# Folding the first normalisation into the qkv weights of a fused transformer kernel

## The edit

The host also passes the source transposed, so xT is made from the raw source: ScalarE rounds it to its high part and GpSimd subtracts the low one. The mean is taken out of the weights in the set-up: each weight row is scaled by g1, and the g1-weighted column mean of the weights is subtracted. The reciprocal deviation of each token is applied to the products: for v as the scale of ScalarE's copy, for k in VectorE's bias operation, and for q, whose tokens lie along the free axis, by a VectorE product in PSUM with a row that goes to DRAM and comes back broadcast over the partitions. GpSimd makes the deviation from VectorE's statistics, in eight small operations of which the diff shows the first two and the last. `store_rstd` and `load_wide` are the way of the deviation to DRAM and back. The xhat transposes are gone, q comes first in step 0, and the second q feature stands behind the state on VectorE. src_sb, srcT_sb, xT and the deviations have two buffers. w2_raw and f2_raw share memory with w1_raw and w_scaled, and their loads come later. The qkv weights are loaded in two halves on two queues.

```diff
-def build(nc, src, qkv_w, out_w, w1, w2, fw1, fw2, cols_in, rows_in, const_in, out):
+def build(nc, src, src_t, qkv_w, out_w, w1, w2, fw1, fw2, cols_in, rows_in, const_in, out):
     src_rows = src.rearrange("s (p t) d -> (s p) (t d)", t=T)
     out_rows = out.rearrange("s (p t) d -> (s p) (t d)", t=T)
+    src_cols = src_t.rearrange("s p c n -> (s p) (c n)")
+    rstd_dram = nc.dram_tensor("rstd_dram", (S, N), F32, kind="Internal").ap()
...
+            qkv_chunks = qkv_w.rearrange("(c p) n -> p c n", p=P)
+            sp.dma_start(qkv_raw[:, 0], qkv_chunks[:, 0]).then_inc(s_wqkv, 16)
+            sp.dma_start(srcT_sb[:, 0], rows_of(src_cols, 0)).then_inc(s_srcT[0], 16)
             sp.dma_start(src_sb[:, 0], src_rows[0:P, :]).then_inc(s_src[0], 16)
+            sp.dma_start(rows_kv[:], rows_in[:, ROW_KV:ROW_KV + 2 * D].broadcast_to([P, 2 * D])).then_inc(s_rows_kv, 16)
             sp.dma_start(ident[:], const_in[:, 0:P]).then_inc(s_const, 16)
-            sp.dma_start(rows_kv[:], rows_in[:, ROW_KV:ROW_KV + 2 * D].broadcast_to([P, 2 * D])).then_inc(s_rows_kv, 16)
+            sp.wait_ge(s_wqkv, 32)
+            sp.wait_ge(s_src[0], 16)
             sp.dma_start(src_sb[:, 1], src_rows[P:2 * P, :]).then_inc(s_src[1], 16)
+            sp.dma_start(srcT_sb[:, 1], rows_of(src_cols, 1)).then_inc(s_srcT[1], 16)
+
...
+            store_rstd(0, 0)
+            load_wide(0, 0)
             sp.dma_start(row_out[:], rows_in[:, ROW_OUT:ROW_OUT + D].broadcast_to([P, D])).then_inc(s_rows_out, 16)
             sp.dma_start(mask[:], const_in[:, P:P + KW]).then_inc(s_mask, 16)
             sp.dma_start(out_raw[:], out_w.rearrange("(c p) n -> p c n", p=P)).then_inc(s_wout, 16)
             def attention_step(i, slot, more):
 
                 if more:
+                    sp.wait_ge(xl_done, 2 * (i + 1))
+                    sp.dma_start(srcT_sb[:, slot], rows_of(src_cols, i + 2)).then_inc(s_srcT[slot], 16)
+                if not isinstance(i, int) or i < S - 1:
+                    load_wide(i + 1, 1 - slot)
+                if more:
                     sp.wait_ge(srcb_done, i + 1)
-                    sp.wait_ge(xhat_done, T * i + T)
                     sp.dma_start(src_sb[:, slot], rows_of(src_rows, i + 2)).then_inc(s_src[slot], 16)
 
                 if exists(i, 1):
                     sp.wait_ge(x_done, 2 * i)
                     sp.dma_start(rows_of(x_dram, i - 1), x_sb[:]).then_inc(s_stored, 16)
-
+                if more:
+                    store_rstd(i + 2, slot)
+
+            store_rstd(1, 1)
             attention_step(0, 0, True)
             sp.dma_start(f1_raw[:], fw1.rearrange("(c p) n -> p c n", p=P)).then_inc(s_f1, 16)
...
+            def src_low(j, slot):
+
+                for c in range(C):
+                    pool.wait_ge(xh_done, 2 * j + c + 1)
+                    nc.gpsimd.tensor_tensor(xT[1][:, slot, c], srcT_sb[:, slot, c], xT[0][:, slot, c].bitcast(F32),
+                                            ALU.subtract).then_inc(xl_done, 1)
+
+            def src_scale(j, slot):
+
+                b = bn[LN_SRC]
+                pool.wait_ge(stats_done[LN_SRC], T * j + T)
+                nc.gpsimd.tensor_tensor(src_dif[:], b[:, :, 1], b[:, :, 4], ALU.subtract).then_inc(src_level, 1)
+                nc.gpsimd.tensor_tensor(src_m2[:], b[:, :, 2], b[:, :, 5], ALU.add).then_inc(src_level, 1)
...
+                nc.gpsimd.tensor_tensor(rstd_src[:, slot], src_var[:], half4[:], ALU.pow).then_inc(src_rstd_done, 1)
+
             def attention_step(i, slot):
-                scale(pool, LN_SRC, i + 2)
+                src_low(i + 1, 1 - slot)
+                src_scale(i + 2, slot)
                 add_bias(i + 1, 1 - slot)
 
-            scale(pool, LN_SRC, 0)
...
-            def norm_src(j, slot):
-                if exists(j, 1):
-                    act.wait_ge(xTp, 2 * j)
-                src_landed(act, j, slot)
-                normalise(LN_SRC, j, src_sb[:, slot], xhat)
-
-            def v_tile(i, t):
+            def src_high(j, slot):
+                landed(act, s_srcT, j, slot)
+                if exists(j, 2):
+                    act.wait_ge(q_mm, 2 * (j - 1))
+                for c in range(C):
+                    nc.scalar.activation(xT[0][:, slot, c], srcT_sb[:, slot, c], ACT.Copy).then_inc(xh_done, 1)
+
+            def v_tile(i, slot, t):
 
                 act.wait_ge(kv_mm, T * i + t + 1)
                 nc.scalar.activation(v_sb[:, t, :, 0:P],
                                      pKV[:, 1 - t % 2, D:2 * D].rearrange("p (c n) -> p c n", c=C),
-                                     ACT.Copy).then_inc(v_done, 1)
+                                     ACT.Identity, scale=rstd_src[:, slot, t:t + 1]).then_inc(v_done, 1)
 
...
-            norm_src(0, 0)
-            split(0, xTp, xh_done, xT)
-            v_tile(0, 0)
-            v_tile(0, 1)
-            act.wait_ge(xTp, 2)
-            src_landed(act, 1, 1)
-            normalise(LN_SRC, 1, src_sb[:, 1], xhat, (0, 1))
-            k_exp(0, 0)
-            v_tile(0, 2)
-            v_tile(0, 3)
-            k_exp(0, 1)
+            src_high(0, 0)
+            for n, (c, part) in enumerate(qkv_parts):
+                act.wait_ge(scaled, n + 1)
+                nc.scalar.activation(wqkv[0][:, c, part], w_scaled[:, c * 3 * D:(c + 1) * 3 * D][:, part],
+                                     ACT.Copy).then_inc(w_hi_done, 1)
+            kv_part(0, 0)
+            src_high(1, 1)
             act.wait_ge(bq_done, 2 * C)
             q_part(0)
-            normalise(LN_SRC, 1, src_sb[:, 1], xhat, (2, 3))
-            split(1, xTp, xh_done, xT)
 
...
-            def k_tile(i, t):
+            def k_tile(i, slot, t):
 
                 dve.wait_ge(v_done, T * i + t + 1)
-                nc.vector.tensor_tensor(k1[:, t], pKV[:, 1 - t % 2, 0:D], row_k1[:], ALU.add).then_inc(k1_done, 1)
+                nc.vector.scalar_tensor_tensor(
+                    out=k1[:, t], in0=pKV[:, 1 - t % 2, 0:D], scalar=rstd_src[:, slot, t:t + 1], in1=row_k1[:],
+                    op0=ALU.mult, op1=ALU.add).then_inc(k1_done, 1)
+
+            def q_scale(i, slot, m):
+
+                if m == 0:
+                    landed(dve, s_wide, i, slot)
+                dve.wait_ge(q_mm, 2 * i + m + 1)
+                nc.vector.tensor_tensor(pQ[:, m], pQ[:, m], rstd_wide[:, slot], ALU.mult).then_inc(qs_done, 1)
 
...
-                ahead = not last
-                n, j = (LN_X, 0) if isinstance(i, int) and i == S - 2 else (LN_SRC, i + 2)
-                k_tile(i, 0)
+                first_x = isinstance(i, int) and i == S - 2
+                ahead = not last and not first_x
+                k_tile(i, slot, 0)
                 if exists(i, 1):
                     divide(i - 1, 1)
-                k_tile(i, 1)
+                k_tile(i, slot, 1)
                 if spare1:
                     spare1()
-                k_tile(i, 2)
+                k_tile(i, slot, 2)
                 k_features(i, 0)
-                k_tile(i, 3)
+                k_tile(i, slot, 3)
                 if spare2:
                     spare2()
                 k_features(i, 1)
                 if exists(i, 1):
                     split(i - 1, yh_done, yl_done, yT)
+                q_scale(i, slot, 0)
                 if ahead:
-                    if n == LN_X:
-                        dve.wait_ge(s_x, 16)
-                        stats(LN_X, 0, x_in)
-                    else:
-                        src_stats(j, slot)
-                    moments_level(0, dve, n, j)
+                    src_stats(i + 2, slot, (0, 1))
+                if first_x:
+                    dve.wait_ge(s_x, 16)
+                    stats(LN_X, 0, x_in)
+                q_scale(i, slot, 1)
+                if ahead:
+                    src_stats(i + 2, slot, (2, 3))
+                if first_x:
+                    moments_level(0, dve, LN_X, 0)
                 q_features(i, 0)
-                if ahead:
-                    moments_level(1, dve, n, j)
-                q_features(i, 1)
-                if ahead:
-                    moments_level(2, dve, n, j)
+                if first_x:
+                    moments_level(1, dve, LN_X, 0)
                 if spare3:
                     spare3()
                 kv_state(i)
-                if ahead:
-                    moments_level(3, dve, n, j)
-                    split(i + 1, xh_done, xl_done, xT)
-                else:
+                if first_x:
+                    moments_level(2, dve, LN_X, 0)
+                q_features(i, 1)
+                if first_x:
+                    moments_level(3, dve, LN_X, 0)
+                if last:
                     split(0, x1h_done, x1l_done, x1T)
...
+                nc.vector.tensor_scalar(g1_wide[:, c], ones[:], cols[:, COL_G1 + c:COL_G1 + c + 1], 1.0 / D,
+                                        ALU.mult, ALU.mult).then_inc(setup_dve, 1)
+            for c in range(C):
```

(199 more changed lines are left out.)

37 lines of the change are left out of this document (22 added, 15 removed).

## The program it belongs to

```python
def _layer_norm(x, g, b, eps=1e-5):
    mu = jnp.mean(x, axis=-1, keepdims=True)
    var = jnp.var(x, axis=-1, keepdims=True)
    return (x - mu) * jax.lax.rsqrt(var + eps) * g + b

def _linear_attention(x, qkv_w, qkv_b, out_w, out_b):   # 16 heads of 16
    qkv = (x @ qkv_w + qkv_b).reshape(B, N, 3, N_HEAD, HEAD_D)
    q, k, v = ...
    qf = jax.nn.elu(q) + 1.0
    kf = jax.nn.elu(k) + 1.0
    kv = jnp.einsum('bhnd,bhne->bhde', kf, v)
    y_num = jnp.einsum('bhnd,bhde->bhne', qf, kv)
    y_den = jnp.einsum('bhnd,bhd->bhn', qf, jnp.sum(kf, axis=2))
    y = (y_num / jnp.maximum(y_den, 1e-6)[..., None]).transpose(0, 2, 1, 3).reshape(B, N, C)
    return y @ out_w + out_b

x = src + _linear_attention(_layer_norm(src, g1, be1), qkv_w, qkv_b, out_w, out_b)
h = gelu(_layer_norm(x, g2, be2) @ w1 + b1)
x1 = _layernorm(src + x + h @ w2 + b2)
# Wq = clip(round(W / (mean|W| + 1e-5)), -1, 1)
out = _layernorm(x1 + x1 + relu(x1 @ Wq1.T + fb1) @ Wq2.T + fb2)
```

## The kernel as it stood

| | us |
|---|---|
| median of 3 runs | 927.29 (927.08 to 927.52) |
| the profiled execution, its own time | 926.54 |
| its span in the trace | 924.5 |
| TensorE matmul busy | 903.6 (98%) |
| VectorE busy | 648.7 (70%) |
| ScalarE busy | 538.2 (58%) |
| GpSimd busy | 267.3 (29%) |
| granted clock of TensorE, mean | 0.996 of full speed |

### Its profile

The page is one execution under the profiler, slowest core; times in us unless marked ns, Lnnn a source line. Parts: engine busy times, 40 slices in busy tenths (PEclk is TensorE's granted clock), DMA queues, the critical chain, the costliest instruction groups (busy, mean ns, idle before and its releaser), DMA issues.

```text
span 924.5 us, 16927 instructions
## 1 busy us (share of the span) xinstructions
PE 903.6 (98%) x5870; PEld 822.6 (89%) x5870; DVE 648.7 (70%) x1599; ACT 538.2 (58%) x963; POOL 267.3 (29%) x255
## 2 busy tenths in 40 slices
PE   6999999999999999999999999999999999999996
PEld 4898989989889898989989899898999989899895
DVE  6878878879897476674766757667575765747656
ACT  4666656565556647384573846648375474755723
POOL 3234221312230414224043240423404133141304
PEclk9999999999999999999999999999999999999998
DMA  8221121111201100111011010110101101011001
GB/s 284 70 76 62 46 91 45 68 69 46 103 36 53 62 24 24 49 43 46 23 45 45 23 68 23 45 45 23 68 23 45 45 23 68 23 45 45 1 23 46
DMA packets 15871, 48.40 MB, mean 52 GB/s; under 512 B 1632, under 2 KB 4576, under 8 KB 15840
## 3 DMA queue, kind: packets, MB, share of 16 engines
q1 hardware_dynamic: 15424, 47.20, 14.3%
q10 hardware_dynamic: 416, 0.80, 0.2%
HBM read 31.21 MB, written 16.78 MB: 52 GB/s over the span
## 4 chain that ended last, share of the span: by engine, by line
PE 94%; DVE 4%; ACT 1%; DMA 1%; issue 0%; POOL 0%; ACTq 0%; POOLq 0%
PE pH L1024 34%; PE pO L1024 23%; PE pO L1195 13%; PE pH L1175 12%; PE pT L1016 6%; PE pO L1063 3%; PE pT L1088 2%; PE pH L1088 2%; DVE kf L677 1%; DMA qkv_raw<-qkv_w_dram 1%; DVE uT_l L929 0%; PE pT L1195 0%; DVE fq L782 0%; DVE k L672 0%; PE pO L1119 0%; DVE uT_h L922 0%
## 5 line engine op out<-in xcount | busy, mean ns | idle before, releaser
L244 POOL TENSOR_TENSOR rstd<-veps,half 128x4 f32<-128x4 f32 x63 | 69.2, 1098 | 615.7 <-DVE veps L237 615.7
L883 DVE TENSOR_TENSOR hT_l<-pH,hT_h 128x512 fp32r<-128x512 f32 x128 | 88.4, 691 | 69.1 <-ACT hT_h L564 69.1
L559 ACT ACTIVATE pH<-pH,b1c 128x512 f32<-128x512 f32 x128 | 84.7, 662 | 59.9 <-PE pH L1024 52.5
L450 ACT ACTIVATE x<-r,nmr,rstd 128x256 f32<-128x256 f32 x64 | 33.3, 591 | 137.3 <-POOL nmr L246 137.3
L597 ACT ACTIVATE u_sb<-pH,cols 128x512 f32<-128x512 f32 x128 | 86.9, 690 | 22.6 <-PE pH L1175 22.6
L925 DVE TENSOR_TENSOR uT_l<-u_sb,uT_h 128x512 fp32r<-128x512 f32 x120 | 83.1, 692 | 4.1
L1024 PE MATMUL pH<-x1T_h,w_h 128*128 128x512 f32 x256 | 80.6, 396 | 0.0
L1175 PE MATMUL pH<-x2T_h,fq 128*128 128x512 f32 x256 | 78.6, 390 | 1.2 <-ACT x2T_h L444 0.7
L564 ACT ACTIVATE hT_h<-pH 128x512 fp32r<-128x512 f32 x128 | 77.1, 603 | 3.5
L1024 PE MATMUL pH<-x1T_h,w_l 128*128 128x512 f32 x256 | 79.0, 390 | 0.0
L1024 PE MATMUL pH<-x1T_l,w_h 128*128 128x512 f32 x256 | 78.9, 390 | 0.0
(11 more groups left out here) (149 smaller groups left out, 1986.8 us busy)
## 6 DMA issues: line engine op xcount, KB each, us to landing
src_sb<-src_dram SPq DMA_DIRECT2D x16, 512.0 KB, 3.3
x_dram<-x_sb SPq DMA_DIRECT2D x16, 512.0 KB, 2.6
x_in<-x_dram SPq DMA_DIRECT2D x16, 512.0 KB, 3.3
r_sb<-src_dram SPq DMA_DIRECT2D x16, 512.0 KB, 3.3
out_dram<-o_sb SPq DMA_DIRECT2D x15, 512.0 KB, 2.7
w_raw<-w_dram SPq DMA_DIRECT2D x2, 1024.0 KB, 8.8
f_raw<-fw_dram SPq DMA_DIRECT2D x2, 1024.0 KB, 8.4
qkv_raw<-qkv_w_dram ACTq DMA_DIRECT2D x1, 768.0 KB, 6.3
```

The source lines that it names most:

```text
L244: nc.gpsimd.tensor_tensor(rstd[n][:], veps[n][:], half4[:], ALU.pow).then_inc(scale_done[n], 1)
L450: nc.scalar.activation(result[:, t], source[:, t], ACT.Identity, bias=nmr[n][:, t:t + 1], scale=rstd[n][:, t:t + 1]).then_inc(norm_done[n], 1)
L559: nc.scalar.activation(pH[:, m % 4], pH[:, m % 4], ACT.Gelu, bias=b1c[:, m:m + 1]).then_inc(g_done, 1)
L883: nc.vector.tensor_tensor(hT[1][:, m], pH[:, m % 4], hT[0][:, m].bitcast(F32), ALU.subtract).then_inc(hl_done, 1)
```

## Timing with the edit

The edit cost 13.7% of the run time.

The changed kernel took 1054.46 us (median of 4 runs, 1053.32 to 1054.86) against 927.18 us before: 1.1372 times, with a 95% interval of 1.1358 to 1.1386. It is 127 us slower.

A forecast was written before the change was run, and what follows sets the result against it. TensorE bounded the old steady step; the longer VectorE chain before the numerators was to make it wait about 0.5 us. The sum was 927.3 - 3.5 + 1, about 924.8 us, between 917 and 930.

The forecast's parts named there:

- TensorE sets the old step, and 0.79 us of transposes leave it.: In a steady attention step TensorE never waits; the eight xhat transposes, 0.79 us before the projection, leave it.
- the 12 to 13 us that go with this step: Gain over fifteen steps and the set-up were TensorE still the limit, giving about 914.7 us; not expected.
- Two q products on VectorE delay the last q feature, and TensorE waits 0.5 us a step.: Two q scalings in PSUM, 1.2 us, lengthen VectorE's chain before the numerators; TensorE waits about 0.5 us a step.
- Some 3.5 us stay, and 1 us is lost in the ternary steps.: Some 0.3 us a step stay, 3.5 us over a dozen; late steps with VectorE's ternary work lose about 1 us.
- The round trip matters at the start, for nothing in the middle case and 3 us in the worst.: At the start the round trip queues ahead of out_w and w1; no gain counted, at worst 3 us more stall.
- the middle case: The whole kernel's forecast of 924.8 us, with nothing counted as gained at the start.
- the worst: The DMA round trip stalls the first two steps by 3 us more, wait per step reaches 0.9 us: about 931 us.

## Review

### Why the prediction was wrong

The main cause of the slowdown is the way of the reciprocal deviations through DRAM, and of it the store: 512 pieces of 4 bytes, one for each token, which take 10.9 us to land. Put alone into the old kernel, the round trip took it from 927.2 to 1049.1 us. With the round trip taken out and q left unscaled, the changed kernel fell from 1054.5 to 935.1 us. With the same bytes in 128 pieces of 16 bytes, in another order of tokens, it took 948.2 us. (The kernels at 1049.1 and 948.2 us, and those at 1012.6 and 1012.5 us below, were run once each.)

The prediction in steps:

- *TensorE sets the old step, and 0.79 us of transposes leave it.* Right for the steady step. With round trip and q product both away it took 15.65 us instead of 16.47 us. The kernel took 920.5 us, 6.7 us less than before and not the 12 to 13 us that go with this step, in part because its first store of x left 4.1 us late.
- *Two q products on VectorE delay the last q feature, and TensorE waits 0.5 us a step.* Right in kind, and a little small: 0.7 us in the steps without the round trip. Besides the products, ScalarE's copy of v takes 471 ns with a scale for each partition instead of 382 ns, and VectorE's k tile 484 ns instead of 424 ns, both in front of the same chain. The two q products cost 14.6 us in all (935.1 against 920.5 us, q unscaled in both).
- *Some 3.5 us stay, and 1 us is lost in the ternary steps.* Wrong by about 10 us even with no round trip: that kernel took 935.1 us against the 924.8 us forecast, 8 us over the old one. The steady step gains 0.04 us, not 0.3 us. The first store of x is 2.7 us late, where nothing was counted, and the last of the attention phase some 7 us.
- *The round trip matters at the start, for nothing in the middle case and 3 us in the worst.* This step failed, and it is the main one. The store itself got no price, though it had 512 destinations; it took 10.9 us, where a source load of 512 KB took 3.2 us in the old kernel. And only the set-up's queue was followed. There the forecast named the right waits, the round trip ahead of out_w and VectorE waiting for out_w, but counted nothing for them: the first two stores took 8.7 and 14.9 us, VectorE waited 12.8 us for out_w, and the first store of x left 36 us late. In each step of the loop the queue of SyncE reads: load the transposed source, wait for the store just issued, load the row, load the source. The source load left some 11 us after the store and landed 5.4 us later, while VectorE stood in front of that source's statistics with the q features behind them in its queue. TensorE idled 5.96 us a step.

The store does its harm in two ways. With the wait for the store moved behind the source load the time fell by 42 us only, to 1012.6 us: the source load then left early and still took 11.4 us to land instead of the 3.8 us with no round trip. With the wait there and the store issued from ScalarE's queue as well, the time was the same, 1012.5 us, and for some 8 us all transfers together moved 3 to 52 GB/s, and up to 426 GB/s right after. So the order of waits in one queue alone is worth about a third of the loss, and besides that the pieces slow the large transfers of either queue. The Trainium skill says as much in "DMA: Bandwidth & Descriptors", section "Issuing engines are not separate DMA queues": transfers started by different engines run on the same 16 DMA engines in the end. The runs agree, with 1012.5 against 1012.6 us. With larger pieces and the waits left where they were, 106 of the 127 us were gone. The same page of the Trainium skill, section "Specifications", puts the smallest transfer for full rate at 512 bytes; pieces of 4 and of 16 bytes both lie far below. The fall from 10.7 to 3.4 us for the same bytes shows a cost that does not go by the byte. How a piece slows the large transfers is open: the trace books only 2.0% of the engines' time to the small pieces and 72.6% to the slowed packets of the large ones.

The clock added to it: after 5.96 us of idle time the granted clock of TensorE was 0.50 (1.2 GHz), and the numerators took 3.4 us instead of 1.77 us. Of the 6.9 us that a steady step grew, 1.6 us are this.

The traces also place the loss of the kernel without the round trip. By its stores of x it was 2.7 us behind the old kernel at the first, 4.3 us at the fifth, 4.1 us at the tenth and 7.3 us at the last of the attention phase, so the late steps lost some 3 us, where the forecast counted 1 us. What stays open is what costs it at the start and there; no run took that apart.

### What to carry to other kernels

Before pricing a transfer by its bytes, count its pieces: a store that turns a column of partitions into a row of DRAM is one piece for each element, here 2 KB in 10.9 us, more than three times the 3.2 us of a 512 KB load before. Then read what stands behind its wait in the same queue, in each round of the loop and not only at the start, and which engine's queue puts the awaited work ahead of the critical one. Moving such a store to another queue gained nothing here (1012.5 against 1012.6 us), as it slowed the transfers of both queues; making its pieces larger gained 106 us, though the row then stood in another order of tokens, which a kernel would have to allow for.

### What the runs showed of the hardware that was not expected

- 512 pieces of 4 bytes took 10.7 us to land (median of the steady steps), 128 pieces of 16 bytes 3.4 us: 0.02 to 0.03 us a piece in both, beside other transfers. The first store, with nothing else under way, took 8.7 and 1.4 us, so a quarter of the pieces took a sixth of the time. Beside the 4-byte pieces a 512 KB load took 11.4 us instead of 3.8 us.
- In that first store of 4-byte pieces the trace has all of its 528 packets between 12.8 and 13.4 us, and the store landed at 20.6 us: for 7 us before the landing the DMA engines are booked as idle. A low busy share of the DMA engines does not say that no store is under way.
- ScalarE's copy of a 128x256 tile from PSUM took 382 ns plain and 471 ns with a scale read from a column of SBUF. By the Trainium skill, "ScalarE: Activation LUTs", section "What ACT_TABLE_LOAD costs", each such operand adds about 93 ns; the 89 ns here agree. VectorE's operation on a 128x256 tile from PSUM took 424 ns as an addition of a row and 484 ns as a product with a column and an addition of the row.
